# Histogram matmuls of a graph kernel: 64 moving columns each, or 128

### What does this kernel compute?

```python
k = jnp.einsum('nhd,hkd->nhk', x, Wk)[col] * W_k      # col = dst
qk = (q[row] * k).sum(-1) / sqrt(DK)                  # row = src
alpha = segment_softmax(qk, row)
aggr = segment_sum(alpha * msg[col], row)             # layer 0
...
e = leaky_relu(el[src] + er[dst]); alpha = segment_softmax(e, dst)
rst = segment_sum(alpha * feat[src], dst)             # layer 1
```

### Which lines change?

Each histogram product now streams 128 columns: the low one-hots of its tile and, behind them, those of the next one. The PSUM tile is 64x128, and only its first 64 columns are read. The one-hot buffer has a ninth tile, which is cleared once, so that the last product of a group has something to stream.

```diff
--- before.py
+++ after.py
@@ -340,38 +340,39 @@
 
     dve.wait_ge(H.counted, g + 1)
     for k in (0, 1):
-        last = nc.vector.tensor_tensor(H.oh[:, q, k], bc(E.iota[:, None, 0:B], [P, GS, B]),
+        last = nc.vector.tensor_tensor(H.oh[:, q, k, 0:GS], bc(E.iota[:, None, 0:B], [P, GS, B]),
                                        bc(parts[k][:, tiles_][:, :, None], [P, GS, B]), ALU.is_equal)
     last.then_inc(H.oh_ready, 1)
 
 
 def histogram_open(nc, pe, H):
     pe.sem_inc(H.counted, 2)
-    nc.tensor.matmul(H.ps[:, :], H.zero[:, 0:B], H.zero[:, 0:B], start=True, stop=False)
+    nc.tensor.matmul(H.ps[:, :], H.zero[:, 0:B], H.zero[:, :], start=True, stop=False)
 
 
 def histogram_group(nc, pe, H, g, q):
 
     pe.wait_ge(H.oh_ready, g + 1)
     for j in range(GS):
-        last = nc.tensor.matmul(H.ps[:, :], H.oh[:, q, 0, j], H.oh[:, q, 1, j], start=False, stop=False)
+        last = nc.tensor.matmul(H.ps[:, :], H.oh[:, q, 0, j], H.oh[:, q, 1, j:j + 2].rearrange("p t c -> p (t c)"),
+                                start=False, stop=False)
     last.then_inc(H.counted, 1)
 
 
 def histogram_close(nc, H):
-    nc.tensor.matmul(H.ps[:, :], H.zero[:, 0:B], H.zero[:, 0:B], start=False, stop=True).then_inc(H.done, 1)
+    nc.tensor.matmul(H.ps[:, :], H.zero[:, 0:B], H.zero[:, :], start=False, stop=True).then_inc(H.done, 1)
 
 
 class Hist:
     def __init__(self, nc, sb, ps, sem, n, tiles_n):
         self.n = tiles_n
-        self.oh = sb(n + "_hoh", [P, 2, 2, GS, B], BF16)
-        self.zero = sb(n + "_hzero", [P, B], BF16)
+        self.oh = sb(n + "_hoh", [P, 2, 2, GS + 1, B], BF16)
+        self.zero = sb(n + "_hzero", [P, 2 * B], BF16)
         self.c = sb(n + "_hc", [B, 4, B], F32)
         self.i = sb(n + "_hi", [B, 2], I32)
         self.nt = sb(n + "_hnt", [B, 4], F32)
         self.M = sb(n + "_hM", [B, 512], F32)
-        self.ps = ps(n + "_hps", [B, B], F32)
+        self.ps = ps(n + "_hps", [B, 2 * B], F32)
         self.psb = ps(n + "_hpsb", [B, 512], F32)
         self.oh_ready = sem(n + "_hoh_ready")
         self.counted = sem(n + "_hcounted")
...
-    link(nc.vector.tensor_copy(H.c[:, 0], H.ps[:, :]))
+    link(nc.vector.tensor_copy(H.c[:, 0], H.ps[:, 0:B]))
...
+                nc.vector.memset(H.oh[:, :, 1, GS, :], 0.0)
                 nc.vector.memset(H.zero[:, :], 0.0).then_inc(s_hz, 1)
...
+                nc.vector.memset(HS.oh[:, :, 1, GS, :], 0.0)
                 nc.vector.memset(HS.zero[:, :], 0.0).then_inc(s_hz, 1)
```

### What does the profiler show before the change?

One profiled execution on the slowest core, in us unless ns is written; L12 is line 12 of the kernel. 1 busy time (PEld: TensorE's weight loads), 2 busy tenths in 40 slices (PEclk: granted clock), 3 DMA queues, 4 the chain that ended last, 5 costly groups with the idle time before them and its releaser, 6 DMA issues. The chain is left out here.

```text
span 3659.5 us, 52231 instructions
## 1 busy us (share of the span) xinstructions
PE 2411.3 (66%) x14512; PEld 1719.6 (47%) x14513; DVE 1774.0 (48%) x3810; ACT 606.5 (17%) x1135; POOL 1395.6 (38%) x1374
## 2 busy tenths in 40 slices
PE   8645454526576777646555636777776299988997
PEld 4423232316344444435444325666665188876333
DVE  5745655553565666658765461111111766663001
ACT  4412121215111111123200101111110000002221
POOL 2037777750377777730000006777775000000000
PEclk9966666655555555555577555555555555559998
DMA  9931111110433333335255003222224022220000
GB/s 142 269 91 36 39 36 39 36 27 31 133 96 94 94 96 92 96 95 162 88 177 172 0 0 58 59 61 57 59 59 38 10 66 69 69 70 1 0 0 9
DMA packets 146048, 258.24 MB, mean 71 GB/s; under 512 B 51889, under 2 KB 73666, under 8 KB 145886
## 3 DMA queue, kind: packets, MB, share of 16 engines
q1 hardware_dynamic: 92894, 166.46, 16.1%
q0 software_dynamic: 52608, 91.35, 11.7%
q10 hardware_dynamic: 512, 0.01, 0.0%
HBM read 164.35 MB, written 96.50 MB: 71 GB/s over the span
## 5 line engine op out<-in xcount | busy, mean ns | idle before, releaser
L831 POOL DMA_INDIRECT by_src<-payS,RS_row x464 | 478.7, 1032 | 322.9 <-DVE payS L813 174.8
L1461 POOL DMA_INDIRECT g_g<-table,g_idx x464 | 441.6, 952 | 380.6 <-DVE g_oh L1517 239.0
L2262 POOL DMA_INDIRECT by_dst<-payD,RD_row x416 | 430.5, 1035 | 179.0 <-issue 131.0
L1497 PE MATMUL g_psR<-ertab,g_ohT 64*128 x928 | 216.6, 360 | 165.6 <-DVE lg L1534 160.1
L1497 PEld LDWEIGHTS g_psR<-ertab,g_ohT 64*128 64x128 f32 x928 | 206.2, 325 | 211.5 <-issue 211.5
L1596 PE MATMUL a_ps<-rows,a_val 128*128 x1248 | 285.9, 421 | 18.6 <-DVE a_val L1610 18.5
L1596 PEld LDWEIGHTS a_ps<-rows,a_val 128*128 128x128 f32 x1248 | 272.0, 331 | 52.7 <-issue 52.7
L1532 DVE TENSOR_TENSOR g_sum<-g_g,g_psR 128x32 f32<-128x32 f32 x116 | 21.8, 188 | 469.4 <-DMA g_g<-table,g_idx 469.4
L1490 PE MATMUL g_psT<-ident,g_oh 128*64 128x128 f32 x928 | 228.1, 427 | 15.0 <-DVE g_oh L1517 15.0
L1610 DVE SCALAR_TENSOR_TENSOR a_val<-a_nodes,keyD,lg 128x128 f32 x632 | 174.8, 347 | 93.3 <-issue 93.3
L357 PE MATMUL S_hps<-S_hoh 128*64 128x64 bf16 x416 | 33.0, 244 | 277.4 <-DVE S_hoh L343 277.4
(11 more groups left out here) (460 smaller groups left out, 4628.8 us busy)
## 6 DMA issues: line engine op xcount, KB each, us to landing
by_src<-unset POOLq DMA_DIRECT2D x8, 3770.0 KB
l_rows<-by_src SPq DMA_DIRECT2D x58, 520.0 KB
a_rows<-by_src SPq DMA_DIRECT2D x58, 520.0 KB, 4.5
rows<-by_dst_h SPq DMA_DIRECT2D x78, 292.0 KB, 2.8
by_dst_h<-g_g SPq DMA_DIRECT2D x116, 146.0 KB
RS_line<-line_src SPq DMA_DIRECT2D x60, 256.0 KB, 3.3
lineD<-line_dst SPq DMA_DIRECT2D x60, 256.0 KB, 3.6
RD_line<-line_edge SPq DMA_DIRECT2D x54, 256.0 KB, 3.3
```

What stands on the lines that cost most here:

```text
L831: nc.gpsimd.indirect_dma_start(out=E.ss_rows, out_offset=bass.IndirectOffsetOnAxis(ap=R.row[:, par, j:j + 1], axis=0), in_=pay[:, par, j, ...
L1461: nc.gpsimd.indirect_dma_start(out=g[:, par, j, :], out_offset=None, in_=E.table1, in_offset=bass.IndirectOffsetOnAxis(ap=idx[:, par, j:j ...
L1497: last = nc.tensor.matmul(psR[:, j], ohT[:, par, j], E.ertab[:, bass.ds(b, 1), :], start=True, stop=True)
L2262: nc.gpsimd.indirect_dma_start(out=E.sd_rows, out_offset=bass.IndirectOffsetOnAxis(ap=R.row[:, par, j:j + 1], axis=0), in_=pay[:, par, j, ...
```

### How fast was the old version?

| what | value |
|---|---|
| time, median of 3 | 3653.66 us |
| profiled execution, its own time | 3661.19 us |
| its span | 3659.5 us |
| mean granted TensorE clock | 0.614 |
| PE busy (share of the span) | 2411.3 us (66%) |
| histogram products (line 357), D | x416, from 21.0 to 120.5 us |
| histogram products (line 357), S | x416, from 230.3 to 778.3 us |
| scatters (line 2262) | x416, from 230.0 to 790.5 us |

### What was expected?

The prediction took TensorE, paying by the column, to bound the front, and GpSimd, by a little, the sort by dst. Sum: 3654 + 26 (front) + 10 (sort) = 3690 us, range 3660 to 3706 us.

### Did it help?

The kernel now needs 0.56% more time.

| | before | changed |
|---|---|---|
| time, median | 3653.82 us (4 runs) | 3674.97 us (4 runs) |
| ratio of the times | | 1.0056, 95% interval 1.0037 to 1.0075 |
| profiled execution, its own time (span) | 3661.19 (3659.5) us | 3673.66 (3671.9) us |
| histogram by dst, first to last product | 21.0 to 120.5 us | 21.4 to 95.0 us |
| the phase after the front starts | 206.3 us | 196.9 us |

The account below looks back on a forecast made before the run.

Parts of the forecast that it names:

- the two terms: The predicted costs: 26 us for the front phase and 10 us for the sort by dst, added to 3654 us.
- This phase pays by the column: Front phase: TensorE's time goes by streamed columns, so each histogram product costs 62 ns more, 1.0 us a chunk, 26 us.
- The histogram should grow by 8 x 53 ns = 0.43 us a step: Sort by dst: eight wider products between one-hots and counts, at 0.83 ns a column, add 22 us over 52 steps.
- is the slower side by a little: Sort by dst: GpSimd, at 10.8 us per 8 scatters, lags some 4 us and hides that much, leaving 18 us.
- A longer burst should run more of its tail at the higher clock: Sort by dst: the clock rises near each burst's end, so the 18 us left were taken as 10 us.
- the 10 us put down for the sort: Sort by dst: 22 us of histogram growth, 18 us after GpSimd's lag, taken as 10 us for the clock.
- the 26 us for the front: Front phase: 16 histogram products a chunk at 62 ns more each, over 26 chunks, all on the path.

### Why the total was met and the two terms were not

The main cause of the measured slowdown of 21 us is the histogram by src: in the phase that sorts by dst, VectorE's one-hots, the histogram, the counts product, the lookup and VectorE's next one-hots wait for each other in a ring, and this ring sets the step of the sort. The eight wide products stand ahead of the counts product in it, and hold it back by 1.00 us a step instead of 0.57 us, 52 times. With that histogram alone widened the kernel took 23.8 us more (ratio 1.0068; the kernel before took 3645.38 us beside these runs); with both wide but the histogram by src issued one step later, behind the counts, it took as long as the kernel before (3645.04 against 3645.38 us). The histogram by dst, in the front phase, widened alone, moved the time by 0.13%.

The prediction was 3690 us, in a range of 3660 to 3706 us, and 3674.97 us was measured. Its parts stood thus:

- *"This phase pays by the column ... over 26 chunks 26 us, all on the path."* This step failed, twice. The price per column was nearly right in the first chunks, where 16 wide products took 1.85 us for 0.99 us, 0.86 us more and not 1.0 us. After those, at 30.15 us, TensorE's clock rose to its higher level: the f32 product beside them, untouched, fell from 2.07 to 1.12 us, and the histogram ended at 95.0 us instead of 120.5 us. And the front was not on the path: it ends with the fills of the two sorted tables with -1, which keep the DMA engines full (share 1.03 from 90 to 190 us) and whose last packet ended 0.95 or 0.96 us before the next phase's first product in every trace. With the wide histogram in the front alone, TensorE waited 36.2 us at the barrier and the next phase started at 199.4 us; with it narrow, 7.1 us and 198.0 us. The term is next to nothing (0.13%, at most 0.22%). A front 26 us slower would by estimate still have cost 11 to 19 us, as TensorE waited only 7.1 to 15.2 us there in the traces with a narrow front. That TensorE worked without a gap was read as the bound of the phase; the wait of 15.2 us before the next phase's first product was in the trace of before, and was the thing to read.
- *"The histogram should grow by 8 x 53 ns = 0.43 us a step, 22 us over 52 steps."* Held: 0.43 us a step (0.57 to 1.00 us), and from the first to the last product 548.0 us became 572.1 us, 2 us more than the term.
- *GpSimd "is the slower side by a little and lags some 4 us behind at the end, which hides that much."* Failed. That an engine never waits did not mean that it set the pace. Group by group it went at the ring's pace, and the 4 us of lag came from three pauses of 1.7 to 1.9 us between two scatters. The lag stayed (4.9 us at the end before, 5.0 us after), because one scatter a step starts while VectorE builds one-hots and ends only 0.22 us behind them: 1.83 us in place of 1.39 us in the step read, 23.8 us more over 416 scatters, with no wait in the profile. Only with 192 columns did GpSimd wait for rows, 34 times, and end with a lag of 0.8 us. The Trainium skill, "SBUF — State Buffer", section "Who interferes with whom", says that a VectorE instruction with two SBUF inputs contends with a GpSimd instruction that reads SBUF, and that the order of issue decides which of the two blocks. The trace agrees: the two one-hot comparisons (lines 176 and 178) have two such inputs, the scatter that started behind the first of them ended 0.22 us after the second both before and after, and one that started 0.60 us ahead of them took its usual 0.96 us.
- *"A longer burst should run more of its tail at the higher clock", 8 us back.* Failed at 128 columns, where the full 24 us came: the product behind the counts took 0.38 us in place of 0.61 us in 3 of 51 steps only. With 192 columns it did so in 11 of 51, and the second widening added 18.8 us to the ring instead of 22 us.

So the 10 us put down for the sort were 24 us, the 26 us for the front were none, and the sum came within 15 us by luck, because the errors were of opposite sign.

What made the front faster is TensorE's clock. The trace keeps a record of each change of the granted clock, and the first record of the changed kernel is a rise to the higher level at 30.15 us. The f32 products, which nothing in the change touches, took 1.06 to 1.22 us each ahead of it and 0.59 to 0.69 us behind it. In the five kernels with a wide front, the first rise stands between 23.9 and 30.2 us; in the three with a narrow one, between 148.6 and 149.5 us. In the kernel before, at 149.43 us, the products then running doubled their pace too (start us, us, engine, what):

```profile
145.44 3.76 PE L2047 MATMUL e_psW<-W,x 128*128 128x128 f32 x16 [9.19 <-DVE x L2149]
150.67 2.02 PE L2047 MATMUL e_psW<-W,x 128*128 128x128 f32 x16 [1.47 <-DVE x L2149]
```

Wide products in the first 8 of 26 chunks are enough: with 64 columns in the others the clock had risen at 28.70 us and stayed up to 93.55 us (the f32 product still 1.12 us for the pair, the histogram done at 92.3 us). Why 64 columns did not raise the clock and 128 did is open.

### What carries over to other kernels?

Before pricing work in a phase, find what ends the phase: look for the first wait of the next one at the barrier, since an engine that is busy without a gap may still be idle there. An engine that never waits is not thereby the one that sets the pace; compare its mean duration with its shortest (here 1092 against 954 ns), and take work off the other chain, or widen it, to see which follows. Products that only have to be done some time should stand behind those for which a ring waits: moved by one step, the same eight wide products cost nothing.

### What did the runs show of the hardware?

- TensorE's clock stayed at its lower level through 100 us of gapless work with 64-column histogram products (32.00 of 32.00 us busy from 28 to 60 us), and rose at 30.15 us, 9 us after the first of them, when these streamed 128 columns. The Trainium skill, "TensorE: Matmul & The Clock Gate", section "Part 1: The HAM clock gate", says that "the default state is throttled, and activity releases the throttle". The traces agree in that the clock starts low; in the kernel before the activity of the front did not release it, and the first rise came only at 149.43 us.
- The granted clock reads 1.00 ahead of the trace's first clock record, whatever the level. In the kernel before that is up to 149.43 us, so the 1.00 of its windows there, and its share in the mean of 0.614, are no measurement. Two products of 464 f32 columns (line 408) take the same 1.70 us in the front, at a reading of 1.00, and at the end of the sort, at 0.50. Timeline of the kernel before, and windows around each (PE busy first, granted clock third from the end):

```profile
123.97 1.70 PE L408 MATMUL D_hpsb<-D_hM,ones 64*1 64x464 f32 x2 [1.45 <-DVE D_hM L399]
...
781.81 1.70 PE L408 MATMUL S_hpsb<-S_hM,ones 64*1 64x464 f32 x2 [1.45 <-DVE S_hM L399]
```

```profile
781.50:784.00 2.50, 1.70 (x2) 0.08 (x2) 0.71 (x2) 0.00 (x0) 1.98 (x2) 0.50 0.06 14
123.90:125.70 1.80, 1.73 (x3) 0.18 (x3) 0.02 (x1) 1.80 (x1) 0.00 (x0) 1.00 1.00 259
```

  So the pace of a known product is the better witness there: a 64-column bf16 product of the front took 62 ns ahead of the rise and, in the kernel whose front turns narrow after 8 chunks, 39 ns behind it.
- An indirect scatter of 0.96 us took 1.83 us when it started 0.23 us into two one-hot comparisons of VectorE, and up to 2.01 us in the run with 192 columns. Behind every 112 scatters GpSimd paused for 1.7 to 1.9 us instead of 0.3 us (until 383.3, 534.7 and 686.4 us before); its cause is open.
